# Statistics on VectorE and one ring of seven slots for gates and products in a recurrent layer with a ternary feed-forward gate on Trainium2

**Trace summary.** The page is one execution under the profiler, slowest core; times in us unless marked ns, Lnnn a source line. Parts: engine busy times, 40 slices in busy tenths (PEclk is TensorE's granted clock), DMA queues, the critical chain, the costliest instruction groups (busy, mean ns, idle before and its releaser), DMA issues.

```text
span 2270.8 us, 26508 instructions; the slowest of 8 cores (2245.4 to 2270.8 us)
## 1 busy us (share of the span) xinstructions
PE 2050.3 (90%) x9278; PEld 947.9 (42%) x9278; DVE 966.2 (43%) x1251; ACT 913.9 (40%) x885; POOL 482.3 (21%) x589
## 2 busy tenths in 40 slices
PE   2555699999977888799999999999999999999997
PEld 2333343444433333344444444444444444444443
DVE  4666522112467777655632343454232232232222
ACT  5787465665212112565555344553121221221210
POOL 0000011111456666544411122112000000000000
PEclk8777799999998999899999999999999999999999
DMA  9876398898877788999998585898566575675640
GB/s 282 289 262 224 118 323 277 244 329 284 256 208 247 238 247 250 276 274 275 288 322 283 186 279 198 295 318 255 171 161 161 137 168 149 150 175 139 161 120 23
DMA packets 187903, 513.24 MB, mean 226 GB/s; under 512 B 108796, under 2 KB 108796, under 8 KB 150780
## 3 DMA queue, kind: packets, MB, share of 16 engines
q1 hardware_dynamic: 143692, 356.06, 53.1%
q0 software_dynamic: 44080, 155.48, 22.2%
HBM read 400.07 MB, written 88.34 MB: 215 GB/s over the span
## 4 chain that ended last, share of the span: by engine, by line
PE 63%; DMA 16%; POOL 6%; issue 5%; ACT 4%; DVE 3%; SPq 1%; ACTq 1%; DVEq 0%; POOLq 0%
PE ps L668 31%; PE ps L716 26%; DMA sh<-a_scr 7%; DMA at<-bc_scr 5%; POOL yb L541 3%; PE ps L616 3%; PE ps L706 2%; DMA a_scr<-sh 2%; POOL at L568 2%; DMA stg<-w1B 1%; POOL h_scr L561 1%; ACT i L959 1%; DMA h_scr<-sh 1%; DVE sh L860 1%; ACT i L955 1%
## 5 line engine op out<-in xcount | busy, mean ns | idle before, releaser
L668 PE MATMUL ps<-wq,qx 128*128 128x512 fp8e4 x5632 | 1239.9, 383 | 71.0 <-DVE wq L820 56.3
L668 PEld LDWEIGHTS ps<-wq,qx 128*128 128x128 bf16 x5632 | 553.0, 99 | 759.3 <-issue 113.0
L980 ACT ACTIVATE i<-stg,th 128x2048 int16<-128x2048 f32 x132 | 261.4, 1996 | 353.3 <-DVE wq L820 275.5
L860 DVE TENSOR_TENSOR sh<-ps,sh 128x512 f32<-128x512 f32 x176 | 121.1, 688 | 349.6 <-PE ps L668 248.4
L973 ACT ACTIVATE stg<-stg 128x2048 f32<-128x2048 f32 x124 | 235.7, 1901 | 66.1 <-DMA stg<-w2T 60.6
L1075 ACT ACTIVATE sh<-ps,hsd 128x512 f32<-128x512 f32 x64 | 44.0, 687 | 533.5 <-PE ps L716 533.5
L561 POOL DMA_DIRECT2D h_scr<-sh x176 | 148.7, 845 | 510.1 <-DVE sh L860 497.8
L1023 ACT ACTIVATE sh<-ps,sx 128x512 f32<-128x512 f32 x176 | 119.9, 683 | 301.4 <-PE ps L668 240.8
L939 DVE TENSOR_TENSOR sh<-sh 128x512 f32<-128x512 f32 x64 | 44.3, 692 | 423.1 <-ACT sh L1075 422.8
L716 PE MATMUL ps<-qx,wq 128*128 128x512 fp8e4 x928 | 205.5, 379 | 0.0
L716 PE MATMUL ps<-qx,at 128*128 128x512 fp8e4 x928 | 205.5, 379 | 0.0
(11 more groups left out here) (117 smaller groups left out, 1394.0 us busy)
## 6 DMA issues: line engine op xcount, KB each, us to landing
stg<-w2T SPq DMA_DIRECT2D x88, 1024.0 KB, 10.4
stg<-w1B SPq DMA_DIRECT2D x84, 1024.0 KB, 10.6
stg<-w3B SPq DMA_DIRECT2D x84, 1024.0 KB, 11.0
h_scr<-sh POOLq DMA_DIRECT2D x176, 256.0 KB, 7.1
stg<-h_scr SPq DMA_DIRECT2D x64, 704.0 KB, 6.5
at<-bc_scr POOLq DMA_DIRECT2D x64, 384.0 KB, 7.6
a_scr<-sh POOLq DMA_DIRECT2D x80, 256.0 KB, 8.2
sh<-a_scr POOLq DMA_DIRECT2D x80, 256.0 KB, 6.9
```

The lines of the kernel that those rows point to most:

```text
L668: ins = pe.matmul(bank(u)[:], qx[:, t * C + c * 128:t * C + (c + 1) * 128], wq_s((m, hb))[:, c * HB:(c + 1) * HB], start=(c == 0), stop=(c ...
L860: v.tensor_tensor(hs(k), bank(u)[:], ga(k), ALU.mult).then_inc(s_eb, 1)
L980: sc.activation(i16_s(n), stg_s(p), AF.Copy, scale=wscale(PIECES[p][1])).then_inc(s_pc, 1)
```

**Old kernel.**

| | us |
|---|---|
| median of three runs | 2273.24 |
| lowest, highest | 2263.54, 2288.12 |
| profiled execution, own time | 2272.39 |
| its span, slowest core | 2270.8 (others from 2245.4) |
| PE busy | 2050.3 (90%) |
| DVE, ACT, POOL busy | 966.2, 913.9, 482.3 |
| HBM traffic of a core | 400.07 MB read, 88.34 MB written |

**Computes.**

```python
def act_quant(x):
    scale = 127.0 / clip(max(abs(x), axis=-1, keepdims=True), EPS)
    return clip(round(x * scale), -128.0, 127.0) / scale
def weight_quant(w):
    scale = 1.0 / clip(mean(abs(w)), EPS)
    return clip(round(w * scale), -1.0, 1.0) / scale
def bitlinear(x, w):
    return einsum('bsd,hd->bsh', act_quant(x), weight_quant(w))

def attn(p):                       # residual = p
    x = layer_norm(p, ln_w, ln_b) @ in_proj_W.T          # 2048 -> 96
    x = silu(depthwise_conv3(x) + conv_b)
    B, C, dr = split(x @ x_proj_W.T)                     # 16, 16 and 6 columns
    delta = softplus(dr @ dt_proj_W.T + dt_proj_b) * 0.001
    # state of 96 x 16: s = exp(delta*A)*s + delta*B*u ; y = sum(s*C)
    y = scan(x, delta, -exp(A_log), B, C) + x * D_param
    return y @ out_proj_W.T + p
def ffn(x):                        # w1, w3: 5632 x 2048, w2: 2048 x 5632
    return bitlinear(silu(bitlinear(x, w1)) * bitlinear(x, w3), w2)

xn = layernorm(x)
out = x + attn(xn) * silu(ffn(xn))
```

**Modification.** In the prologue VectorE computes mean and variance with bn_stats and bn_aggr, one tile ahead of its use, and ScalarE keeps the two roots and copies the transposed tile out of PSUM. The first four tiles of x are issued first, on SyncE's queue, then the constants, with the projection's weights laid out contiguously. Of the 40 sums of w1 four stand behind the loop, and of the last four pieces VectorE sums two and ScalarE two. Gates and products share one ring of seven slots of 512 columns: the product is written over its gate. ScalarE issues the gates' stores and loads (the load four units ahead of its use) and the products' stores, after VectorE's maximum of the product. The convolution writes to a place of its own, the two small projections are one matmul, and 24 conversions of w3 and of the next block stand three units apart.

```diff
@@ -71,8 +89,8 @@
-for _t in range(NT):
-    for _ in range(((_t + 1) * 40) // NT - (_t * 40) // NT):
+for _t in range(NT + 1):
+    for _ in range(((_t + 1) * 36) // NT - (_t * 36) // NT if _t < NT else 4):
@@ -93,12 +111,8 @@
-for _u in range(U2B, U3):
-    _t, _hb = _u % 16, (_u - U2B) // 16
-    if _hb < EARLY - 1 and _t in (1, 5, 9, 12):
-        _put(AFTER[_u], _q3.pop(0))
-    elif _hb == EARLY - 1 and _t in (1, 3, 5, 7, 9, 11, 13, 14):
-        _put(AFTER[_u], _q3.pop(0))
+for _i in range(24):
+    _put(AFTER[U2B + 1 + 3 * _i], _q3.pop(0))
@@ -47,6 +48,23 @@
+def gslot_a(j):
...
+def gslot_b(k):
...
+def nload(g):
@@ -292,9 +306,9 @@
-    ga = lambda j: sh[:, (j % 3) * HB:(j % 3 + 1) * HB]
-    hs = lambda k: sh[:, (3 + k % 3) * HB:(4 + k % 3) * HB]
     KB = 256
+    gs = lambda g: (sh[:, (g % NG) * HB:(g % NG + 1) * HB] if g % NG < 6
+                    else at[:, 44 * KB:46 * KB])
@@ -454,9 +469,19 @@
-        for t in range(NT):
+        for t in range(NT + 1):
             for p in PRO[t]:
                 load_piece(p)
+            if t < 2:
+                first_x(2 + t)
+            if t == 0:
+                sy.dma_start(out=inproj_sb, in_=dr["inprojT"][:]).then_inc(s_cst, 16)
+                for src, dst in (("lnw", lnw_sb[:]), ("lnb", lnb_sb[:]),
+                                 ("Alog", A_sb[:]), ("Dp", Dp_c),
+                                 ("convw", sm[0:D, 0:3]), ("convb", convb_c),
+                                 ("dtb", dtb_c), ("xprojT", xprojT_sb[:]),
+                                 ("dtT", dtT_sb[2 * NST:2 * NST + RK, :])):
+                    sy.dma_start(out=dst, in_=dr[src][:]).then_inc(s_cst, 16)
@@ -543,25 +557,12 @@
-            if kind == "a" and u < U2B:
-                g.wait_ge(s_ea, u + 1)
-                g.dma_start(out=dr["a_scr"][hb, t], in_=ga(u)
-                            ).then_inc(s_as[u % 3], 16)
...
-            if u == U2B - 1:
-                for k in range(3):
-                    load_gate(k)
-            if kind == "b":
-                k = BORD[UNITS[u]]
-                g.wait_ge(s_eb, k + 1)
-                g.dma_start(out=dr["h_scr"][t * 128:(t + 1) * 128, hb * HB:(hb + 1) * HB],
-                            in_=hs(k)).then_inc(s_hs[k % 3], 16)
-                if k + 3 < NEARLY:
-                    load_gate(k + 3)
@@ -644,6 +640,13 @@
+            if t == 1:
+                pe.wait_ge(s_cst, 16 * NCST)
+                for c in range(NCC):
+                    ins = pe.matmul(ps[6][0:D, 0:1], inproj_sb[:, c * D:(c + 1) * D],
+                                    lnb_sb[:, c:c + 1], start=(c == 0),
+                                    stop=(c == NCC - 1))
+                ins.then_inc(s_bv, 1)
@@ -720,22 +721,25 @@
-        v.wait_ge(s_cst, 16 * NCST)
-        v.wait_ge(s_gset, 1)
-        v.wait_ge(s_bv, 1)
-        v.tensor_copy(bvec_c, ps[6][0:D, 0:1])
-        ip3 = inproj_sb.rearrange("p (a d) -> p a d", a=NCC)
-        v.tensor_tensor(ip3, ip3, lnw_sb[:].unsqueeze(2).to_broadcast([128, NCC, D]),
-                        ALU.mult).then_inc(s_fold, 1)
+        def x_stats(t):
+            b6 = bst[:, (t % 2) * 24:(t % 2 + 1) * 24]
+            if t < 4:
+                v.wait_ge(s_xf[t], 16)
+            else:
+                v.wait_ge(s_x[t % 4], 16 * (t // 4))
+            for i in range(4):
+                v.bn_stats(b6[:, 6 * i:6 * i + 6], xt(t)[:, i * 512:(i + 1) * 512])
+            v.drain()
+            v.bn_aggr(mv[:, 2 * t:2 * t + 2], b6).then_inc(s_st, 1)
...
-            v.wait_ge(s_st, t + 1)
...
-            v.tensor_scalar(xt(t), xt(t), nmc[:, c1], r12c[:, c1], ALU.add, ALU.mult
-                            ).then_inc(s_zn, 1)
+            v.tensor_scalar(xt(t), xt(t), mv[:, 2 * t:2 * t + 1], r12c[:, c1],
@@ -752,37 +756,38 @@
-        def z_out(t):
-            g, o = t // 4, (t % 4) * 128
-            for b in range(4):
-                v.wait_ge(s_zt, 4 * t + b + 1)
-                if t % 4 == 0 and g >= 1:
-                    v.wait_ge(s_ip, 4 * (g - 1) + b + 1)
-                v.tensor_copy(zT[:, 4 * b:4 * b + 4, o:o + 128],
-                              ps[b][:].rearrange("p (a b) -> p a b", b=128)
...
+        v.wait_ge(s_gset, 1)
+        x_stats(0)
         for t in range(NT):
+            if t + 1 < NT:
+                x_stats(t + 1)
             x_head(t)
-            if t >= 1:
-                z_out(t - 1)
+            if t == 2:
+                v.wait_ge(s_bv, 1)
+                v.tensor_copy(bvec_c, ps[6][0:D, 0:1])
+                ip3 = inproj_sb.rearrange("p (a d) -> p a d", a=NCC)
+                v.tensor_tensor(ip3, ip3,
+                                lnw_sb[:].unsqueeze(2).to_broadcast([128, NCC, D]),
+                                ALU.mult).then_inc(s_fold, 1)
             if t % 4 == 2 and t > 4:
                 ip_out(t // 4 - 1)
-        z_out(NT - 1)
-        ip_out(NT // 4 - 1)
...
+        def mean_sum(m):
             v.drain()
             v.wait_ge(s_pc, MPASS[m])
+            if m == "1":
+                v.wait_ge(s_ds, 2)
             v.tensor_reduce(wcol(m), mtmp[:, WS[m] * NK2:(WS[m] + 1) * NK2], AXX, ALU.add
                             ).then_inc(s_msum, 1)
@@ -840,27 +845,28 @@
-        for p in D1:
+        for p in D1[:2]:
             dual_sum(p)
-        mean_sum(1, "1")
+        mean_sum("1")
+        mean_scale(1, "1")
         for p in D1:
             clip_piece(p)
+        ip_out(NT // 4 - 1)
...
             if kind == "b":
                 k = BORD[UNITS[u]]
                 v.wait_ge(s_mm, u + 1)
+                g = gslot_b(k)
                 if k < NEARLY:
-                    v.wait_ge(s_al[k % 3], 16 * (k // 3 + 1))
+                    v.wait_ge(s_al[g % NG], 16 * nload(g))
                 else:
                     v.wait_ge(s_ea, k + 1)
-                if k >= 3:
-                    v.wait_ge(s_hs[k % 3], 16 * ((k - 3) // 3 + 1))
-                v.tensor_tensor(hs(k), bank(u)[:], ga(k), ALU.mult).then_inc(s_eb, 1)
+                v.tensor_tensor(gs(g), bank(u)[:], gs(g), ALU.mult).then_inc(s_eb, 1)
                 v.drain()
-                v.tensor_reduce(hmx[:, t * NHB + hb:t * NHB + hb + 1], hs(k), AXX, ALU.max,
-                                apply_absolute_value=True)
+                v.tensor_reduce(hmx[:, t * NHB + hb:t * NHB + hb + 1], gs(g), AXX, ALU.max,
+                                apply_absolute_value=True).then_inc(s_hm, 1)
@@ -875,25 +881,28 @@
             if u == U_SUM3:
-                mean_sum(2, "3")
-            if u == U_FIN2:
-                mean_sum(3, "2")
+                mean_sum("3")
+                mean_scale(2, "3")
+            if u == U_SUM2:
+                mean_sum("2")
+            if u == U_TOT2 + 1:
+                mean_scale(3, "2")
...
                 v.wait_ge(s_pj, j + 1)
-                v.tensor_copy(bc_sb[:, cols], ps[6][0:2 * NST, :]).then_inc(s_pje, 1)
-                v.tensor_copy(dr_sb[:, cols], ps[7][0:RK, :]).then_inc(s_pje, 1)
+                v.tensor_copy(bcd_sb[:, cols], ps[6 + j % 2][0:2 * NST + RK, :]
+                              ).then_inc(s_pje, 1)
@@ -949,18 +961,23 @@
-        def x_stats(t):
+        def x_roots(t):
             c1 = slice(t, t + 1)
-            sc.wait_ge(s_x[t % 4], 16 * (t // 4 + 1))
-            sc.activation(dump, xt(t), AF.Copy, accum_out=ssum[:, c1])
-            sc.drain()
-            sc.activation(nmc[:, c1], ssum[:, c1], AF.Copy, scale=-1.0 / C)
-            sc.drain()
-            sc.activation(dump, xt(t), AF.Square, bias=nmc[:, c1], accum_out=ssq[:, c1])
-            sc.drain()
-            sc.activation(std1[:, c1], ssq[:, c1], AF.Sqrt, scale=1.0 / C, bias=eps_c)
-            sc.activation(std12[:, c1], ssq[:, c1], AF.Sqrt, scale=(1.0 + EPS) / C,
-                          bias=eps2_c).then_inc(s_st, 1)
+            va = mv[:, 2 * t + 1:2 * t + 2]
+            sc.wait_ge(s_st, t + 1)
+            sc.activation(std1[:, c1], va, AF.Sqrt, bias=eps_c)
+            sc.activation(std12[:, c1], va, AF.Sqrt, scale=1.0 + EPS, bias=eps2_c
+                          ).then_inc(s_sq, 1)
+        def z_out(t):
+            g, o = t // 4, (t % 4) * 128
+            for b in range(4):
+                sc.wait_ge(s_zt, 4 * t + b + 1)
+                if t % 4 == 0 and g >= 1:
+                    sc.wait_ge(s_ip, 4 * (g - 1) + b + 1)
+                sc.activation(zT[:, 4 * b:4 * b + 4, o:o + 128],
+                              ps[b][:].rearrange("p (a b) -> p a b", b=128), AF.Copy
+                              ).then_inc(s_zev, 1)
@@ -993,14 +1010,24 @@
+        x_roots(0)
         for t in range(NT):
-            x_stats(t)
+            if t + 1 < NT:
+                x_roots(t + 1)
+            if t >= 1:
+                z_out(t - 1)
             for p in PRO[t]:
                 sum_piece(p)
-            if t >= 2:
-                q_out(t - 2)
-        q_out(NT - 2)
+            if t >= 1:
+                q_out(t - 1)
+        z_out(NT - 1)
```

(167 more changed lines are left out.)

6 lines of the change are left out of this document (4 added, 2 removed).

**Forecast.** The prediction took ScalarE, then transfers, to bound the prologue, and VectorE's gate waits to cost TensorE time between 565 and 1,100 us, elsewhere TensorE itself: 2273 - 42 - 33 = 2198 us, range 2,160 to 2,240 us.

**Effect.** Run time went down by 3.3%.

The changed kernel takes 2192.05 us (median) against 2268.39 us of the kernel before in the same comparison: a ratio of 0.9667, 95% interval 0.9622 to 0.9712. The profiled execution took 2194.20 us, its slowest core (core 5) 2192.7 us. A few executions of every kernel fall into a slower state (2295.11 us here) and stay out of the ratios.

The account below looks back on a forecast made before the run.

Parts of the forecast that it names:

- two gains of 42 and 33 us: 42 us from an earlier first product after the prologue, 33 us from fewer gate waits between 565 and 1,100 us.
- The prologue gives 42 us: Before the units: the first product comes near 238 us instead of 280 us, 42 us gained.
- 10 to 10.5 us a tile: Prologue loop: estimated time per tile on either ScalarE or VectorE after the statistics move to VectorE.
- the 13.2 of the forecast: Prologue of the kernel before: the stage was taken to need some 13.2 us a tile.
- The first statistics start 15 us earlier: Start of the prologue: tiles come before the constants, so the first statistics start some 15 us earlier.
- The transfers become the floor: Prologue: weight pieces and tiles, 63 MB at 330 GB/s, set a floor of 191 us, more with gaps.
- The tail behind the loop: End of the prologue: about 15 us before the first product, with four weight sums moved there; no separate gain claimed.
- VectorE waits for gates because their loads stand in GpSimd's queue: Units, 565 to 1,100 us: loads behind the scan's additions make VectorE wait 80 us; roughly 65 us lost there.
- The scan's own loop lets through only half of the 65 us: Units, 565 to 1,100 us: the scan's loop, 14 to 16 us per four units, limits the gain to 33 us.
- Elsewhere TensorE is full and nothing changes: Outside the prologue and 565 to 1,100 us: TensorE is full, so no gain or loss was counted.
- ScalarE's new waits in order: Units: waits before stores and loads could delay weight conversions 0.6 us per product, 106 us in all, giving 2,337 us.

**Why the prediction was right, and which steps of it were off.**

The main cause of the 78 us between the two profiled executions is twofold. The prologue ends 35 us earlier, and the units, with gates and products in a ring of seven slots whose transfers ScalarE begins, run about 70 us faster at the same clock, of which a lower granted clock in the first 137 us of the units takes back about 28 us on the cores that set the time. The prediction of 2198 us (2160 to 2240) held, with 2192.05 us measured; its two gains of 42 and 33 us were measured as 34.8 and 42.5 us. That the sum came within 6 us is in part luck, as the steps show.

- *The prologue gives 42 us.* It gave 34.8 us on the slowest core. The forecast put the first unit at 238 us, 42 us before the 280 us that it took for the kernel before; it came at 239.9 us, but the kernel before had started it at 274.7. The 238 was met for another reason than the one given: the floor by transfers, 191 us, and a tail of 15 give 206 us, and the 32 us left over had no cost of their own. TensorE, which I had left out, fills them. I had taken 10 to 10.5 us a tile from ScalarE's and VectorE's own work; the changed kernel takes 12.2 us, since its groups of the projection start at 69.9, 118.4 and 167.5 us, four tiles apart (before: 80.8, 137.9 and 193.5 us, 14 us a tile and not the 13.2 of the forecast). In every fourth tile the projection's matmuls stand between the transposes, some 17 us, and ScalarE waits for TensorE's transposes of the quantized tile, 36.7 us in all (37.3 before). With three quarters of the projection left out a tile takes 10.3 us, as estimated, and the first unit started at 207 to 215 us instead of 232 to 243 us.
- *The first statistics start 15 us earlier.* Right: they started 14 us earlier (8.3 us, not 22.7). But the fourth tile of x, issued at 20.1 us behind ten constants and four weight pieces, landed only at 44.0 us, and VectorE stood 12.1 us. The first group of the projection was 11 us earlier in the end.
- *The transfers become the floor.* They did not: the DMA engines were busy 80 to 87% between 60 and 180 us. They are the next limit, 97% busy from 60 to 120 us once three quarters of the projection were left out.
- *The tail behind the loop.* Missed altogether, and worth 11 us: with the old division of the work, but the projection's last group read out after the clips, the first unit started at 262 us in the mean, against 273 us before. The new division itself is worth 25 us of that start (237 us in the mean). In the kernel's time it is worth less and is poorly resolved: 0.9759 of the kernel before (0.9675 to 0.9842) with the old division against 0.9667 (0.9622 to 0.9712) with the new. The low clock, 28 us where it occurs, works against it.
- *VectorE waits for gates because their loads stand in GpSimd's queue, and this costs the time between 565 and 1100 us.* Right in its place, wrong in its cause. The table has the mean length of the units over the cores at a clock of 1.00, one execution each (two for the last), and in brackets how long VectorE of the slowest core waited for gates from HBM and for the scan's multiplication on GpSimd, from 490 us on:

| issued by | two rings of three slots | one ring of seven, loads four ahead |
|---|---|---|
| GpSimd | 1311 us (gates 80, scan 67) | 1281 us (gates 24, scan 127) |
| ScalarE | 1284 us (gates 71, scan 12) | 1240 us (gates 27, scan 20) |

  The issuing engine alone gives 27 us, the ring (with the rest of the change behind the first unit, such as the spacing of 24 conversions, and with the lead of four units; none of these was tried apart) 30 us, both together 71 us, more than the sum. Each takes away one wait. The ring ends the wait for gates, whoever issues them. The issuing engine hardly touches that wait; it ends the one for the scan, whose multiplications stood on GpSimd behind the products' stores. With seven slots issued by GpSimd, GpSimd stands 113 us before those stores until VectorE has the maximum, and 41 us before loads until old stores have landed; VectorE in turn waits 127 us for the scan.
- *The scan's own loop lets through only half of the 65 us.* Wrong in its size: the units gained 71 us. The loop is there, GpSimd waits 245 us for its rows, but it seldom held up TensorE: TensorE was idle for only 23.0 us before matmuls of the units, 71.0 before (56.3 of them for quantized weights that VectorE had not clipped yet). The other 23 of the 71 us gained are mostly clock, which I had not counted: after a pause of TensorE the granted clock is lower for some microseconds (0.52 for 5 us after one that ended at 710 us). Its mean was 0.97, 0.91 and 0.96 in the stretches 500 to 650, 650 to 850 and 850 to 1100 us of the kernel before, and 1.00, 0.97 and 0.99 in the changed kernel; over 600 us that is some 24 us, by my estimate from these figures.
- *"Elsewhere TensorE is full and nothing changes."* This step failed. TensorE was full, but in the first 137 us of the units six of eight cores ran at a granted clock of 0.81 (219 matmuls in 60 us against 254 and 255 on the two cores at 1.00). These six took 1254 to 1277 us for the units and the two others 1232 and 1240. Over two executions of the changed kernel the means are 1268 and 1240 us: 28 us given back. Two errors, a gain set too low by about 38 us and a loss of 28 us not seen, nearly cancelled, by luck.
- *ScalarE's new waits in order* were the strongest way to a slower kernel. They are real (74.4 us before weight conversions between 490 and 1100 us) but lie in its idle time and cost nothing that the units show: TensorE's wait for quantized weights fell from 56.3 to 6.3 us.

The low clock is tied to the new prologue and not to the ring: it appeared on four of eight cores when the prologue alone was put into the kernel before, on two when GpSimd issued the transfers of the changed kernel and on two when only a quarter of the projection was left, and on none in the profiles of the kernel before, of the old prologue with the new ring, and of ScalarE's issue alone. The tie is not strict. Of the executions without a profile only mean clocks are known; in two of those with the old prologue and the new ring, cores 2 and 3 had 0.955 to 0.960 and the longest spans, up to 2226 us, where the rest had 0.967 to 0.974, and in two of the kernel before the same cores had 0.946 to 0.951 beside 0.956 to 0.960. Over all executions that enter the ratios and whose clocks are listed, a pair of cores lies 0.009 or more below the highest core in 13 of 15 with the new prologue and in 7 of 22 with the old. So the new prologue makes it frequent rather than possible. What in the new prologue brings it on stays open. A busier TensorE before the first unit (44 of 60 us between 120 and 180 us, 34 with the old prologue) does not explain it alone: with a quarter of the projection it was busy 35 and 38 of 60 us on the two cores that then ran at 0.81.

**What to carry to other kernels.**

When a transfer waits behind unrelated work in an engine's program, look at both reasons for the wait, the engine that issues it and the slot that it needs; taking away one leaves the other, and here only both together gave 71 us instead of 27 or 30. See which wait each of the two removes: here the slots removed the wait for the data and the issuing engine the wait for the unrelated work. Before a prologue is costed by its two busiest engines, cost the third one at the point where its long stretch stands in order between their hand-overs. And if a change makes TensorE start its dense work earlier, compare the granted clock of that stretch core by core, because the slowest core sets the time.

**What the runs showed of the hardware.**

The granted clock of 0.81 was new to me. On core 5 of the changed kernel, stretches of 5 and 10 us show it at 0.59 while TensorE is almost idle ahead of the first unit, at 0.81 from 245 us on, and at 1.00 again by 390 us, with TensorE busy throughout. The granted clock of each row stands before its last two figures:

```profile
230.00:240.00 10.00, 1.35 (x5) 0.64 (x4) 2.04 (x6) 8.77 (x7) 0.00 (x0) 0.59 0.11 48
240.00:245.00 5.00, 4.65 (x12) 1.07 (x10) 3.28 (x3) 4.00 (x3) 0.00 (x0) 0.62 0.90 257
245.00:250.00 5.00, 4.45 (x18) 1.87 (x19) 1.06 (x2) 2.58 (x3) 0.00 (x0) 0.81 1.02 285
...
370.00:380.00 10.00, 10.00 (x40) 4.16 (x39) 1.23 (x1) 7.52 (x8) 0.00 (x0) 0.81 0.53 172
380.00:390.00 10.00, 10.00 (x47) 4.51 (x46) 2.68 (x2) 9.77 (x8) 0.00 (x0) 0.98 0.24 92
390.00:400.00 10.00, 10.00 (x48) 4.47 (x46) 3.24 (x3) 9.44 (x13) 1.04 (x2) 1.00 0.80 241
```

Full speed is 2.4 GHz and the lower of the two levels 1.2 GHz; 0.81 lies between them and holds as steadily as a level of its own, 40 matmuls in 10 us against 48. It came in pairs of neighbouring cores (0 and 1, 4 to 7; in a second profiled execution 2 and 3; with the new prologue alone 2, 3, 6 and 7) and ended after about 137 us, while TensorE went on without a gap. Whether the time or the work of the other engines ended it, no run separates.

The short pauses in the units of the kernel before show the other cost of waiting. From 695 to 710 us TensorE of core 7 was busy 4.7 of 15 us; the clock fell to 0.50, was still 0.52 in the next 5 us, with work again, and 1.00 after that:

```profile
705.00:710.00 5.00, 0.00 (x0) 0.00 (x0) 4.91 (x3) 0.00 (x0) 4.95 (x3) 0.50 0.78 251
710.00:715.00 5.00, 3.79 (x10) 1.44 (x11) 4.82 (x5) 3.15 (x2) 2.29 (x4) 0.52 0.59 127
715.00:720.00 5.00, 5.00 (x25) 2.23 (x23) 2.76 (x5) 0.00 (x0) 2.14 (x4) 1.00 1.00 363
```

The Trainium skill, page "TensorE: Matmul & The Clock Gate", section "Seeing it yourself", describes a peak-current limiter that brings a die to 13/16 of the full clock once three of its cores run dense matmuls, and holds it while the load lasts. By that rule the size agrees with the trace (0.8125 against 0.81). The extent does not: here two cores of a die kept 1.00 beside two at 0.81, and in the profile of the kernel before eight cores ran the same stretch at 1.00. The duration does not agree either: it ended after some 137 us with TensorE as busy as before. The measurement decides.
